# Sorted expert tiles: halves of the neighbour sums alternate with halves of the own products

### Which function is being tuned?

```python
def sage_conv(h, W_l, b_l, W_r):
    aggr = jax.ops.segment_sum(h[src], dst, num_segments=n) * inv_deg
    return aggr @ W_l + b_l + h @ W_r
for e in range(NUM_EXPERTS):           # 4
    h = x                              # (1250, 512)
    for l in range(LAYERS):            # 2
        h = jax.nn.relu(sage_conv(h, Wl[e, l], bl[e, l], Wr[e, l]))
    expert_outs.append(h)
sel = jnp.take_along_axis(expert_outputs, top_i[:, :, None], axis=1)   # top 2
out = jnp.sum(sel * top_v[:, :, None], axis=1)
x = _layernorm(x + out)
```

### What was edited?

PE now does five blocks of the neighbour sums, half of the own products, the other five blocks, the turning of the next counts, the transposes of AGN, the other half of the own products, the transposes of the next own rows, and the AGT products. VectorE adds the former tile's bias before the low part of block 8, applies its ReLU before that of block 9, adds the row behind block 9 and ahead of the scaling of the sums, and spreads the five steps of the norm over the first five low parts of the next tile. ScalarE's copies are reordered to match. Tile 0 keeps the own products behind all ten blocks.

```diff
--- before.py
+++ after.py
@@ -432,27 +432,26 @@
             for s in range(RING):
                 act.sem_inc(waited_a, 1)
                 nc.scalar.copy(RH[:, s, :], hidden(here, s)).then_inc(part_high, 1)
-            own_rows(0)
 
             def slot(j, half, before, last=False):
                 e, following = experts_of(act, regs, j)
                 for s in range(RING, NT):
                     high(j, e, s)
+                if isinstance(j, int) and j == 0:
+                    own_rows(0)
                 if not last:
-                    for s in range(2):
+                    for s in range(RING - 1):
                         high_of_next(j, following, s)
                     turned_rows(j + 1)
-                    for s in range(2, 4):
-                        high_of_next(j, following, s)
-                if before == 1:
-                    root(j - 1)
                 act.wait_ge(nearT_ps, j + 1)
                 act.sem_inc(waited_a, 1)
                 nc.scalar.copy(AGT, ps[:, 3, :].rearrange("p (k n) -> p k n", n=P)).then_inc(nearT_read, 1)
                 if not last:
+                    high_of_next(j, following, RING - 1)
+                if before == 1:
+                    root(j - 1)
+                if not last:
                     own_rows(j + 1)
-                    for s in range(4, RING):
-                        high_of_next(j, following, s)
 
             def root(j):
 
@@ -653,71 +652,91 @@
                 dve.sem_inc(waited_v, 1)
                 nc.vector.tensor_tensor(RL[:, s % RING, :], hidden(e, s), RH[:, s % RING, :].bitcast(F32), ALU.subtract).then_inc(part_low, 1)
 
-            def finish(rank, j, half, between):
+            def finish(rank, j, half):
+
 
 
                 mine = LIST[:, bass.ds(j, 1), :].rearrange("p a c -> p (a c)")
-                dve.wait_ge(slot_ps, j + 1)
-                dve.sem_inc(waited_v, 1)
-                dve.wait_ge(slot_bias[half], 8 * (j - half) + 16)
-                dve.sem_inc(waited_v, 1)
+                row = BASE[:, half, :]
 
                 at = j * 2 if rank == 0 else (j - TR) * 6 + TR * 2
 
-                def then(n, ins):
-                    ins.then_inc(made, 1)
+                def made_by(n):
                     dve.wait_ge(made, at + n)
                     dve.sem_inc(waited_v, 1)
 
-                then(1, nc.vector.tensor_tensor(BIASED, ps[:, half, :], BB[:, half, :], ALU.add))
-                dve.sem_inc(slot_read, 1)
-                then(2, nc.vector.tensor_scalar(BIASED, BIASED, 0.0, None, ALU.max))
-                between()
-                row = BASE[:, half, :]
-                dve.wait_ge(base_loaded, 16 * (j + 1))
-                dve.sem_inc(waited_v, 1)
-                added = nc.vector.scalar_tensor_tensor(row, BIASED, mine[:, 3:4].bitcast(F32), row, ALU.mult, ALU.add)
-                if rank == 0:
-                    added.then_inc(row_ready, 1)
-                    return
-                then(3, added)
-                then(4, nc.vector.bn_stats(STATS[:, :], row))
-                then(5, nc.vector.bn_aggr(MV[:, :], STATS[:, :]))
-                nc.vector.tensor_scalar(RSTD[:, :], MV[:, 1:2], EPS, None, ALU.add).then_inc(var_ready, 1)
-                dve.wait_ge(std_ready, j - TR + 1)
-                dve.sem_inc(waited_v, 1)
-                then(6, nc.vector.reciprocal(RSTD[:, :], RSTD[:, :]))
-                nc.vector.tensor_scalar(row, row, MV[:, 0:1], RSTD[:, 0:1], ALU.subtract, ALU.mult).then_inc(row_ready, 1)
+                def biased():
+                    dve.wait_ge(slot_ps, j + 1)
+                    dve.sem_inc(waited_v, 1)
+                    dve.wait_ge(slot_bias[half], 8 * (j - half) + 16)
+                    dve.sem_inc(waited_v, 1)
+                    nc.vector.tensor_tensor(BIASED, ps[:, half, :], BB[:, half, :], ALU.add).then_inc(made, 1)
+
+                def above():
+                    made_by(1)
+                    dve.sem_inc(slot_read, 1)
+                    nc.vector.tensor_scalar(BIASED, BIASED, 0.0, None, ALU.max).then_inc(made, 1)
+
+                def added():
+                    made_by(2)
+                    dve.wait_ge(base_loaded, 16 * (j + 1))
+                    dve.sem_inc(waited_v, 1)
+                    nc.vector.scalar_tensor_tensor(row, BIASED, mine[:, 3:4].bitcast(F32), row, ALU.mult, ALU.add).then_inc(row_ready if rank == 0 else made, 1)
+
+                def spread():
+                    made_by(3)
+                    nc.vector.bn_stats(STATS[:, :], row).then_inc(made, 1)
+
+                def mean():
+                    made_by(4)
+                    nc.vector.bn_aggr(MV[:, :], STATS[:, :]).then_inc(made, 1)
+
+                def variance():
+                    made_by(5)
+                    nc.vector.tensor_scalar(RSTD[:, :], MV[:, 1:2], EPS, None, ALU.add).then_inc(var_ready, 1)
+
+                def inverse():
+                    dve.wait_ge(std_ready, j - TR + 1)
+                    dve.sem_inc(waited_v, 1)
+                    nc.vector.reciprocal(RSTD[:, :], RSTD[:, :]).then_inc(made, 1)
+
+                def normalized():
+                    made_by(6)
+                    nc.vector.tensor_scalar(row, row, MV[:, 0:1], RSTD[:, 0:1], ALU.subtract, ALU.mult).then_inc(row_ready, 1)
+
+                return [biased, above, added], [spread, mean, variance, inverse, normalized] if rank else []
 
             here, = experts_of(dve, regs[0:1], 0)
             for s in range(RING):
                 low(0, here, s)
 
             def slot(j, half, before, last=False):
+
+
                 e, following = experts_of(dve, regs, j)
+                sums, norms = finish(before, j - 1, 1 - half) if before is not None else ([], [])
                 for s in range(RING, NT):
+                    if s > NT - 3 and sums:
+                        sums[s - NT + 2]()
                     low(j, e, s)
+                if sums:
+                    sums[2]()
                 dve.wait_ge(part_used, (j + 1) * NT)
                 dve.sem_inc(waited_v, 1)
                 if before is not None:
                     dve.wait_ge(nearT_ps, j)
                     dve.sem_inc(waited_v, 1)
                 nc.vector.tensor_scalar(AGN, ps[:, 2, :], LIST[:, bass.ds(j, 1), :].rearrange("p a c -> p (a c)")[:, 4:5].bitcast(F32), None, ALU.mult).then_inc(near_read, 1)
-
-                def ahead():
+                for s in range(RING):
+                    if norms:
+                        norms[s]()
                     if not last:
-                        for s in range(2):
-                            low(j + 1, following, s)
-                if before is None:
-                    ahead()
-                else:
-                    finish(before, j - 1, 1 - half, ahead)
-                if not last:
-                    for s in range(2, RING):
                         low(j + 1, following, s)
 
             slots(dve, slot)
-            finish(RANKS - 1, SLOTS - 1, 1, lambda: None)
+            for part in finish(RANKS - 1, SLOTS - 1, 1):
+                for do in part:
+                    do()
 
         @block.tensor
         def _(pe):
@@ -871,18 +890,16 @@
                     mm = nc.tensor.transpose(ps[:, 4, k * P:(k + 1) * P], OWN[:, half, k * P:(k + 1) * P], ident[:, :])
                 mm.then_inc(own_ps, 1)
 
-            def near(j):
+            def near(j, tiles):
 
                 def rows_of(dt):
-                    for s in range(NT):
+                    for s in tiles:
                         pe.wait_ge(part_low, j * NT + s + 1)
                         pe.sem_inc(waited_t, 1)
                         for part in (RH, RL):
                             mm = nc.tensor.matmul(ps[:, 2, :], ATS[:, s, :].bitcast(dt), part[:, s % RING, :].bitcast(dt), start=(s == 0 and part is RH), stop=(s == NT - 1 and part is RL))
                         mm.then_inc(part_used, 1)
 
-                pe.wait_ge(turned, j + 1)
-                pe.sem_inc(waited_t, 1)
                 with pe.If(beyond < 1):
                     rows_of(F32R)
                 with pe.If(beyond > 0):
@@ -892,34 +909,49 @@
                 e, = experts_of(pe, regs, j)
                 bank = ps[:, half, :]
 
-                def weights(side, k):
-                    return W[:, bass.ds(e, 1), side, k, :].rearrange("p a d -> p (a d)")
-
-                near(j)
+                def product(side, k):
+                    own = (AGT, OWT)[side]
+                    weights = W[:, bass.ds(e, 1), side, k, :].rearrange("p a d -> p (a d)")
+                    return nc.tensor.matmul(bank, own[:, k, :], weights, start=(side == 1 and k == 0), stop=(side == 0 and k == KT - 1))
+
+                def first_half():
+                    pe.wait_ge(own_read, j + 1)
+                    pe.sem_inc(waited_t, 1)
+                    if not isinstance(j, int) or j > 1:
+                        pe.wait_ge(slot_read, j - 1)
+                        pe.sem_inc(waited_t, 1)
```

(26 more changed lines are left out.)

### Where does the old version spend its time?

The page is one execution under the profiler, slowest core; times in us unless marked ns, Lnnn a source line. Parts: engine busy times, 40 slices in busy tenths (PEclk is TensorE's granted clock), DMA queues, the critical chain, the costliest instruction groups (busy, mean ns, idle before and its releaser), DMA issues. The chain is left out here.

```text
span 1624.1 us, 26859 instructions
## 1 busy us (share of the span) xinstructions
PE 1456.8 (90%) x6104; PEld 788.0 (49%) x6115; DVE 939.7 (58%) x2471; ACT 500.3 (31%) x1031; POOL 391.2 (24%) x314
## 2 busy tenths in 40 slices
PE   7999999999997999998899419999999999999960
PEld 6988784444443555554455204444444444444420
DVE  7988531111101555555666356777777767667778
ACT  3011210000001545445444122224343544544410
POOL 0000004000001122222121173453544434534200
PEclk7999999999998999999999859999999999999985
DMA  4000242312123243333233163454454543543401
GB/s 136 0 0 0 101 173 86 101 47 97 39 91 121 78 127 93 117 98 113 91 111 99 34 175 111 137 163 129 150 145 130 146 139 120 151 133 111 147 14 63
DMA packets 96777, 167.27 MB, mean 103 GB/s; under 512 B 36379, under 2 KB 36630, under 8 KB 96666
## 3 DMA queue, kind: packets, MB, share of 16 engines
q1 hardware_dynamic: 50970, 90.27, 16.6%
q0 software_dynamic: 45696, 75.84, 16.4%
HBM read 139.83 MB, written 26.07 MB: 102 GB/s over the span
## 5 line engine op out<-in xcount | busy, mean ns | idle before, releaser
L1279 PE MATMUL psb<-PR,S 125*128 125x512 f32 x1352 | 597.9, 601 | 28.3 <-issue 27.9
L1279 PEld LDWEIGHTS psb<-PR,S 125*128 125x128 f32 x1352 | 249.0, 191 | 338.6 <-issue 338.0
L1034 POOL DMA_INDIRECT X<-x_mid,IDX x160 | 257.4, 1609 | 61.0 <-issue 42.7
L1093 DVE TENSOR_TENSOR PR<-X,shared_kept 125x256 f32 x640 | 218.0, 416 | 88.7 <-PE psb L1280 79.0
L1093 DVE TENSOR_TENSOR PR<-X 125x256 f32 x640 | 218.3, 416 | 80.0 <-PE psb L1280 75.9
L654 DVE TENSOR_TENSOR RL<-H,RH 128x512 fp32r<-128x512 f32 x240 | 152.5, 686 | 121.1 <-ACT RH L405 89.8
L647 DVE TENSOR_TENSOR AG<-ps,BB 128x512 f32<-128x512 f32 x40 | 27.6, 690 | 239.7 <-PE ps L846 239.7
L846 PE MATMUL ps<-W,shared_kept 128*128 128x512 f32 x320 | 142.4, 598 | 0.0
L846 PE MATMUL ps<-W,XT 128*128 128x512 f32 x320 | 140.6, 592 | 0.0
L764 PE MATMUL ps<-W 125*128 125x128 bf16 x1960 | 122.8, 220 | 0.0
L764 PEld LDWEIGHTS ps<-W 125*128 125x128 bf16 x1960 | 119.4, 99 | 2.1 <-issue 0.4
(11 more groups left out here) (199 smaller groups left out, 1295.4 us busy)
## 6 DMA issues: line engine op xcount, KB each, us to landing
shared_kept<-in_edge_attr SPq DMA_DIRECT2D x10, 2000.0 KB
X<-in_edge_attr SPq DMA_DIRECT2D x10, 2000.0 KB
hidden<-H SPq DMA_DIRECT2D x40, 256.0 KB, 2.0
W<-in_Wl SPq DMA_DIRECT2D x8, 1024.0 KB, 6.1
W<-in_Wr SPq DMA_DIRECT2D x8, 1024.0 KB, 8.8
BB<-in_bl SPq DMA_DIRECT2D x28, 256.0 KB, 3.2
counts<-X SPq DMA_DIRECT2D x10, 640.0 KB, 3.0
X<-x_mid,IDX POOLq DMA_INDIRECT x160, 7.2
```

Of the source, the lines that this page charges most:

```text
L1034: nc.gpsimd.indirect_dma_start(out=X1[0:EP, half, j, :], out_offset=None, in_=dram["x_mid"], in_offset=bass.IndirectOffsetOnAxis(ap=IDX[0: ...
L1093: ins = nc.vector.tensor_tensor(PR[0:EP, c % 2, :, j * EXT:(j + 1) * EXT], X1[0:EP, half, :, bass.ds(off[j], EXT)], X2[half][0:EP, :, bass ...
L1279: nc.tensor.matmul(bank, onehot, PR[0:EP, c % 2, j, :], start=False, stop=True, skip_group_check=True)
```

### What were the times without the change?

| | before |
|---|---|
| median of 3 runs | 1624.9 us (1624.59 to 1626.95) |
| profiled execution | 1625.85 us, its span 1624.1 us |
| PE busy, whole span | 1456.8 us (90%) |
| VectorE / ScalarE busy, whole span | 939.7 / 500.3 us |
| stage of the sorted tiles, 533 to 915 us: PE / VectorE / ScalarE busy | 351.3 / 221.4 / 182.8 us, granted clock 1.00 |
| in that stage PE waited for the AGT copy | 25.9 us in 24 waits, longest 2.3 us |

### Did it help?

The edit saved 2.7% of the run time.

| | before | after |
|---|---|---|
| median | 1624.7 us (4 runs) | 1582.0 us (4 runs, 1581.1 to 1583.2) |
| ratio, 95% interval | | 0.9731 [0.9719, 0.9743] |
| profiled execution, its span | 1625.85 us, 1624.1 us | 1581.1 us, 1579.4 us |
| first to last scaling of the sums (23 tile distances) | 369.7 us | 327.3 us |
| PE busy in the stage | 351.3 us of 382 | 329.5 us of 340 |

The kernel is 42.7 us faster. The two profiled spans differ by 44.7 us, and 42.4 us of that lie between the first and the last scaling; 0.5 us were lost ahead of the first one and 2.8 us gained behind the last. The forecast, 1594 us with a range from 1583, had the direction and the place right and the size too small: 31 us where 43 came.

What follows compares the result with a forecast made beforehand. TensorE bounds the sorted-tile stage, with two holes in each tile. Twelve tiles saving 1.0 us and twelve saving 1.9 give 12 + 22 us, less some 3: 31 us, so 1594 us, range 1583 to 1608.

Steps and rivals of the forecast that it cites:

- which holes close: Sorted-tile stage on PE: slow second half of the sums, and 1.55 us before the AGT products; own products fill both.
- the low parts at 0.62 us each: Second half of the neighbour sums: VectorE paces it, four low parts taking 2.50 us; first-half matmul pairs start 0.46 us apart.
- the wait before the AGT products: PE stands 1.55 us for ScalarE's copy after the transposes; half of the own products, moved behind them, covers it.
- most of the path of a tile: First-rank tile: sums end near 7.1 us, then 1.2, 0.6, 1.75, 0.4 and 3.5; about 14.5 us, 1.0 saved.
- the last term of that sum: AGT products at the end of a first-rank tile, put at 3.5 us of its about 14.5 us.
- the late normalization: Second rank: row normalized about 13.2 us in, AROW gather starts about 16.2, needs 5.3; tile 14.7 us, 1.9 saved.
- The 3 us taken off for the first and last tiles: Sorted-tile stage: some 3 us subtracted from the 12 + 22 us saved over twelve tiles of each rank.
- The way to a slower kernel: Second rank: late store, base and AROW gathers make PE wait 3 us a tile; about 1633 us; chance of slower 0.04.
- its 1.1 us a tile: Second rank's extra time before the change: a tile takes 16.58 us there, 15.46 us in the first rank.

### Why was the prediction too small?

**The main cause of the 43 us.** PE's work sets the time of a sorted tile, and it had holes that its own products now fill. One first-rank tile of the kernel before, from its sums to the next (L881 sums, L857 turned counts, L907 own products, L911 and L871 transposes, L918 AGT products):

```profile
605.71 0.79 PE L881 MATMUL ps<-RH,ATS 128*128 128x512 f32 x1
...
611.76 1.32 PE L857 MATMUL ps<-identr,AROW 128*128 128x128 f32 x10
612.92 3.65 PE L907 MATMUL ps<-W,shared_kept 128*128 x8
616.41 0.60 PE L911 MATMUL ps<-ident,shared_kept 128*128 128x128 f32 x4
616.85 0.60 PE L871 MATMUL ps<-ident,shared_kept 128*128 128x128 f32 x4
618.00 3.70 PE L918 MATMUL ps<-W,shared_kept 128*128 x8 [0.55 <-ACT shared_kept L451]
621.13 0.79 PE L881 MATMUL ps<-RH,ATS 128*128 128x512 f32 x1
```

The sums and the own products took 6.05 and 3.49 us, 9.54 together; after the change they take 7.02 (with half of the own products inside) and 1.72, 8.74 together, because half of the own products gives the low parts time to get ahead of the second half of the sums. From the own transposes to the AGT products it was 1.15 us and is 0.43. These two make the 1.5 us that a first-rank tile gained. In the second rank the hole before the AGT products was 1 us deeper. Three runs show how the holes come back. With no own product between the halves of the neighbour sums the changed kernel took 1620.6 us instead of 1582.0, with 17.3 us of waits for VectorE's low parts in 48 places. With the second half of them ahead of the transposes instead of behind, it took 1598.9 us, with 13.1 us of waits for ScalarE's copy of the transposed sums (AGT) in 23 places. And with VectorE's program put back, it took 1602.6 us, because in the second rank the normalized row, the store behind it and the gather of the next counts came too late: PE waited 12.2 us for those counts and then ran at a lower clock (below). These parts depend on each other and do not add up to 43.

**Right: which holes close.** The prediction named the low parts at 0.62 us each and the wait before the AGT products. After the change PE waits nowhere for AGT's copy, in place of 25.9 us, and the pairs of the second half of the sums start 0.45 to 0.51 us apart instead of 0.60.

**Right: most of the path of a tile.** It forecast, for a first-rank tile, the end of the sums 7.1 us into it, the turned counts at 1.2 us, 0.6 us to the end of AGN's transposes, 1.75 us for half of the own products and 0.4 us for the own transposes. Measured from start to start: 7.02 (600.69 to 607.71 us), 1.25, 0.47, 1.72 and 0.43 us.

**Wrong: the last term of that sum.** The AGT products were put in at 3.5 us, for which no row was named; that is what the own products took before (3.49 us, 612.92 to 616.41), with transposes behind them. Behind the AGT products come the next tile's sums, whose first matmul is recorded as starting while the last product still runs: from the start of the products to that start it is 3.04 us (597.65 to 600.69), and in the kernel before it was already 3.13 (618.00 to 621.13). With the tile counted from that first matmul, the overlap was counted twice. The kernel before would have shown it: its own rows add up to 15.42 us, and with 3.5 us for the last one to 15.8, above the 15.46 us of a tile. The term is 0.46 us too long, in every tile; with 0.16 us of small overestimates it makes 14.55 us instead of the measured 13.93. So the first rank gave 16.6 us in eleven tile distances, where 12 were forecast for twelve tiles.

**Wrong in size: the second rank.** The mechanism was forecast rightly: the late normalization moves the store, the gather of BASE and the gather of AROW, and that gather just meets the next turned counts. But it was put at 14.7 us a tile, the norm ending 13.2 us into it and the gather starting at 16.2 us. In the trace after, one tile starts its sums at 798.71 us and the next one at 812.67 us:

```profile
798.71 0.79 PE L900 MATMUL ps<-RH,ATS 128*128 128x512 f32 x1
...
810.68 0.54 DVE L705 TENSOR_SCALAR shared_kept<-shared_kept,MV,RSTD 128x512 f32<-128x512 f32 x1
...
812.67 0.79 PE L900 MATMUL ps<-RH,ATS 128*128 128x512 f32 x1
...
814.26 0.95 POOL L311 DMA_INDIRECT AROW<-counts,LIST  x1 [0.30 <-issue]
...
819.96 1.32 PE L876 MATMUL ps<-identr,AROW 128*128 128x128 f32 x10 [0.29 <-DMA AROW<-counts,LIST]
```

The norm ends 12.5 us into the tile and the gather starts at 15.55 us, 0.7 us sooner than forecast; its counts are used 5.7 us later (5.3 forecast). PE waits 0.29 us here and 3.8 us in the whole stage. The tile is 14.21 us in the mean. With this gather issued earlier the waits were gone and the tile at 13.95 us, so VectorE's longer list of work is no limit, and the gather adds 0.26 us to PE's own path, near the 0.2 that the forecast added to its 14.5. What made the 14.7 too large is again the term of the AGT products. So the second rank gave 27.4 us in eleven distances where 22 were forecast for twelve tiles, 6.9 of them in the first two (below). The 3 us taken off for the first and last tiles fit: the first tile cost 2.0 us where another gained 1.5, and the last gained 2.8 where another gained 2.4. The way to a slower kernel that the prediction named, PE waiting 3 us a tile behind that chain, did not come about with VectorE's new order (its 1633 us do not quite follow either: 3 us on top of 14.7 are 1.1 above the 16.6 before, over twelve tiles some 1638). A wait behind that chain did come about when only VectorE's order was put back, up to 2.6 us in every other tile, with tiles of 19.5 us at worst; even then the kernel took 1602.6 us and not 1633.

**Missed: why the second rank was slow before.** The prediction took its 1.1 us a tile as it stood, and laid the whole hole of 1.55 us before the AGT products to the copy that follows the transposes. That accounts for the 0.55 us of the first rank. Most of the rest was one misplaced instruction: ScalarE had the square root of the former tile's variance ahead of the AGT copy and stood there for VectorE, with the copy ready to go. The timeline of the kernel before, one second-rank tile:

```profile
777.58 0.15 DVE L686 TENSOR_SCALAR RSTD<-MV 128x1 f32<-128x1 f32 x1
777.85 0.20 ACT L462 ACTIVATE RSTD<-RSTD 128x1 f32<-128x1 f32 x1 [2.44 <-DVE RSTD L686]
777.96 0.58 ACT L451 COPY shared_kept<-ps 128x512 f32<-128x512 f32 x1
```

ScalarE idles 2.44 us before the root, and the copy follows at 777.96 us, 1.7 us after PE's transposes began at 776.24; in the first rank it followed after 0.7 us (617.13 behind 616.41). With the root behind the copy and nothing else changed, the waits for the copy fell from 25.9 to 13.8 us and the kernel from 1624.6 to 1618.5 us; the mean of the last eight tiles fell from 16.6 to 15.8 us, so 0.8 of the 1.1 us. What this order is worth inside the changed kernel was not run. The Trainium skill, PSUM — Partial Sum Buffer, section Engine vs sequencer instructions, says that the queues of ScalarE, VectorE and GpSimdE are strict FIFO. The trace agrees: the copy starts only behind the root, though its input was there.

**Missed: one tile that lost its clock.** The two distances around the first second-rank tiles took 34.9 us before and take 28.1 us now; with the root behind the copy and nothing else changed they took 31.9 us. There the root needed a table load, and all of it stood ahead of the copy. Before, on ScalarE and PE, and the stretches around it with the granted clock third from the right:

```profile
741.47 1.28 ACT L462 ACT_TABLE_LOAD   x1 [1.90 <-DVE RSTD L686]
...
743.73 5.39 PE L918 MATMUL ps<-W,shared_kept 128*128 x8 [2.30 <-ACT shared_kept L451]
```

```profile
740.00:743.70 3.70, 1.43 (x10) 0.91 (x8) 1.47 (x5) 2.22 (x4) 0.00 (x0) 1.00 0.01 4
743.70:746.00 2.30, 2.27 (x3) 1.14 (x4) 2.08 (x4) 0.75 (x2) 1.44 (x2) 0.52 0.00 0
```

PE stood 2.30 us and then ran at a granted clock of 0.52, so the AGT products took 5.39 us instead of 3.70. In the changed kernel the load (1.28 us) stands behind the copy and under PE's work, and the clock stays at 1.00. The Trainium skill, ScalarE: Activation LUTs, section What ACT_TABLE_LOAD costs, gives 1283 ns for the load; the trace agrees with 1.28 us.

### What carries over to other kernels?

When the bounding engine stands for another engine's copy, take a piece of its own independent work and cut it so that a part fits in each hole; then check what the engines off the path now deliver later, above all stores that a fixed queue of gathers stands behind. In an in-order queue, a tiny instruction that waits for a long chain must stand behind the copy on which the bounding engine waits. And when a tile's time is summed from rows, take start to start for every term, with the follower that it will have, and try the sum on the kernel before: the group of eight product matmuls is recorded as some 3.6 us long, and takes 3.49 us ahead of transposes and 3.04 us ahead of the sums.

### What did the hardware show unexpectedly?

Short holes cost PE its clock. A hole of 2.30 us (the kernel before, once) was followed by a granted clock of 0.52. With VectorE's program put back, holes of 2.49, 2.46 and 2.59 us were followed by 0.50, one of 2.16 us by 0.59 to 0.61 until 826 us (the turning behind it took 2.09 us), and one of 2.04 us by 1.00 (1.32 us). What decided between these last two was not tested. 0.50 is the lower of the two levels, 1.2 GHz. Before each hole PE had run at 1.00; after the one of 2.46 us the clock stood at 1.00 again from 761 us. The cost is larger than the hole: behind the 2.46 us the tile lost another 3.0 us to the clock. Holes of 1.44 to 1.73 us, one in each later second-rank tile before the change, did not lower the clock (1.00 from 755 to 915 us). The Trainium skill, TensorE: Matmul & The Clock Gate, section What's actually happening, says of the clock that "activity releases the throttle"; the trace agrees, with 1.00 again after PE had been busy.
